# Block turns and loads by halves, filter taps a step ahead, later first exponentials, selection spread in the ninth step

### What is the reference?

```python
def _rec_attn(x):                       # for each head: two keys and values a token
    q, k, v = (silu(causal_conv(x @ W)) for W in (Wq, Wk, Wv))      # 4 taps a channel
    q, k = l2norm(q) / sqrt(Dh), l2norm(k)
    beta, g = 2 * sigmoid(x @ Wb), -exp(A_log) * softplus(x @ Wa + dt_bias)
    def step(state, inp):
        state = state * exp(g_t)
        for j in range(2):
            u = (v_t[j] - k_t[j] @ state) * b_t[j]
            state = state + outer(k_t[j], u)
        return state, q_t @ state
    o = scan(step, 0, tokens)
    return (rms_norm(o) * norm_w * silu(x @ Wg)) @ Wo

def _xattn(ctx, adj):
    sim = einsum('bnd,bmd->bnm', ctx @ Wq.T, ctx @ Wk.T) / 16
    threshold = top_k(sim, 76)[0][..., -1:]
    A = sigmoid(sim) * (sim >= threshold)
    return (1 - gamma) * adj + gamma * (A + A.T) / 2

def reference(x, ctx):                  # x: 4 x 256 x 256, 8 heads of 128, all float32
    x = x + _rec_attn(layernorm(x))
    x = x + _xattn(ctx, layernorm(x))
    return x + _moe(layernorm(x))       # base and 8 experts, top 2
```

### What was edited?

- Writes of blocks count on two semaphores, one for each half of the chunks, and the loads of blk go by halves: four of 128 KB for two of 256 KB. GpSimd still waits for all of them before it inverts.
- X1 is made by four transposes of eight chunks each for two of sixteen; each half of p32 waits for its own two.
- The taps of a head are copied at the end of GpSimd's step before (of heads 0 and 1 at the start).
- In steps 0 and 1 the two exponentials of stage A move from slots 7 and 2 to slots 10 and 8, their order is turned, and the table load by hand ahead of them goes.
- In step 8 the sigmoids move from slot 7 to slot 3, the rest of tile 6 from slot 5 to slots 1 to 3, the gamma values from slot 9 to slot 4, and tile 7 from slot 9 to slots 4 to 8 (ten operations) and behind slot 11 (ten).
- The tile of the mixing weights lies 416 elements further along.

```diff
--- before.py
+++ after.py
@@ -122,7 +122,7 @@
 
 
 SCALARS_AT = 3
-EXP_AT = {0: 7, 1: 2}
+EXP_AT = {0: 10, 1: 8}
 
 
 def items_at(place):
@@ -335,7 +335,8 @@
     p64_done = sem("p64_done")
     tt_done = sem("tt_done")
     tt_zero = sem("tt_zero")
-    a_out = sem("a_out")
+    a_out0 = sem("a_out0")
+    a_out1 = sem("a_out1")
     blk_in = sem("blk_in")
     inv_step = sem("inv_step")
     inv_done = sem("inv_done")
@@ -454,10 +455,13 @@
             for u in range(2):
                 sp.wait_ge(at_done, 8 * B.h + 4 * u + 4)
                 for q in range(BLOCKS if u == 0 else BLOCKS // 2):
-                    block_out(sp, u, q).then_inc(a_out, 16)
-            sp.wait_ge(a_out, 32 * BLOCKS * (B.h + 1))
-            for k in range(2):
-                sp.dma_start(blk[k * STEPS:(k + 1) * STEPS, :, :].rearrange("p r i -> p (r i)"), blocks).then_inc(blk_in, 16)
+                    block_out(sp, u, q).then_inc((a_out0, a_out1)[u], 16)
+            for u in range(2):
+                sp.wait_ge((a_out0, a_out1)[u], 16 * BLOCKS * (B.h + 1))
+                for k in range(2):
+                    at = STEPS // 2 * u
+                    sp.dma_start(blk[k * STEPS + at:k * STEPS + at + STEPS // 2, :, :].rearrange("p r i -> p (r i)"),
+                                 blocks[at:at + STEPS // 2, :]).then_inc(blk_in, 16)
 
         halves = sums.rearrange("(i p t) -> i p t", i=2, t=STEPS)
 
@@ -686,7 +690,7 @@
                 return
             if kind == "p32":
                 pe.wait_ge(at_done, 8 * h + 4 * n + 4)
-                pe.wait_ge(x1_done, 2 * h + 2)
+                pe.wait_ge(x1_done, 4 * h + 2 * n + 2)
             elif kind == "t32":
                 if n == 0:
                     pe.wait_ge(tt_odd, 8 * BLOCKS * (h + 1))
@@ -913,7 +917,6 @@
 
         def decays(A):
 
-            nc.scalar.preload_act_table_set(LN_EXP)
             act.wait_ge(ex_in, 32 * (A.h + 1))
             a(ex[:, :, :], ex[:, :, :], ACT.Exp).then_inc(ex_done, 1)
 
@@ -921,7 +924,7 @@
 
             act.wait_ge(at_done, 8 * B.h + 8)
             for q in range(BLOCKS // 2, BLOCKS):
-                block_out(act, 1, q).then_inc(a_out, 16)
+                block_out(act, 1, q).then_inc(a_out1, 16)
 
         def pair_decays(A):
 
@@ -1039,6 +1042,7 @@
             s = number(A, B, C, E)
             fill(FIRST)
             if A and s not in EXP_AT:
+                nc.scalar.preload_act_table_set(LN_EXP)
                 decays(A)
             if B:
                 keep_k(B)
@@ -1054,11 +1058,11 @@
                 if s == 0 and slot == SCALARS_AT:
                     scalar_values()
                 if slot == EXP_AT.get(s, -1):
+                    pair_decays(A)
                     decays(A)
-                    pair_decays(A)
                 if s == 1 and slot < 11:
                     context_copies(act, slot, slot + 1)
-                if s == HEADS and slot == 7:
+                if s == HEADS and slot == 3:
                     sigmoids()
                 if A and 2 <= slot:
                     silu(A, slot - 2)
@@ -1203,9 +1207,11 @@
             if B.h:
                 item_done(dve, "p32", B.h - 1, 1)
             tt = TT[B.par][:, :, :, :].rearrange("p b c n -> p (b c) n")
-            for g in range(2):
-                rows_ = slice(2 * g * NB, (2 * g + 1) * NB)
-                v.transpose(X1[rows_, :, :], tt[rows_, :, rows_]).then_inc(x1_done, 1)
+            for n in range(2):
+                ms = slice(n * BC // 2, (n + 1) * BC // 2)
+                for g in range(2):
+                    rows_ = slice(2 * g * NB, (2 * g + 1) * NB)
+                    v.transpose(X1[rows_, ms, :], tt[rows_, ms, rows_]).then_inc(x1_done, 1)
 
         def scan(C, slot):
             c, ph = slot // 3, slot % 3
@@ -1308,11 +1314,12 @@
                     topk(tiles[0], 0, 5 if A else 8)
                 if A and tiles and slot == 2:
                     topk(tiles[0], 5, 9)
-                if not A and tiles and slot == 5:
-                    topk(tiles[0], 8, 2 * ROUNDS)
-                if not A and tiles and slot == 9:
+                if not A and tiles and 1 <= slot <= 3:
+                    topk(tiles[0], 4 * slot + 4, 4 * slot + 8)
+                if not A and tiles and slot == 4:
                     gamma_parts()
-                    topk(tiles[1], 0, 2 * ROUNDS)
+                if not A and tiles and 4 <= slot <= 8:
+                    topk(tiles[1], 2 * slot - 8, 2 * slot - 6)
                 if s == HEADS + 1 and slot < TT_N:
                     mix_mask(slot)
                 if s == HEADS + 1 and 3 <= slot < 3 + TT_N:
@@ -1326,6 +1333,8 @@
                     if tiles:
                         topk(tiles[0], 9, 2 * ROUNDS)
                     norm_sum(A, 1)
+            if not A and tiles:
+                topk(tiles[1], 10, 2 * ROUNDS)
             fill(LAST)
             if C:
                 out_gate(C)
@@ -1339,12 +1348,11 @@
         pool.wait_ge(masks_in, 16)
         pool.wait_ge(small_in, 160)
 
-        def start(A):
-            h = A.h
-            if not isinstance(h, int) or h >= 2:
-                if some(30 * (h - 1)):
-                    pool.wait_ge(conv_step, 30 * (h - 1))
-            g.tensor_copy(cwh[A.par][:, :, :].rearrange("p a k -> p (a k)"),
+        def taps(h):
+
+            if h >= 2:
+                pool.wait_ge(conv_step, 30 * (h - 1))
+            g.tensor_copy(cwh[h % 2][:, :, :].rearrange("p a k -> p (a k)"),
                           cw[:, :, :, :].rearrange("p h a k -> p h (a k)")[:, h, :]).then_inc(cwh_done, 1)
         def norm(A):
 
@@ -1425,7 +1433,7 @@
         def invert(B):
 
             n = 3 + 2 * (NB - 1) - 1
-            pool.wait_ge(blk_in, 32 * (B.h + 1))
+            pool.wait_ge(blk_in, 64 * (B.h + 1))
             for j in range(NB - 1):
                 r, k = j // 2 + 1, NB - 1 - j
                 step_term = term[:, 0:r * k].rearrange("p (r i) -> p r i", i=k)
@@ -1439,9 +1447,9 @@
             if B and B.h:
                 clear(B)
                 unit(B)
-            if A:
-                start(A)
             if A and A.h == 0:
+                taps(0)
+                taps(1)
                 clear(A)
                 unit(A)
                 differences(0)
@@ -1458,6 +1466,8 @@
                 norm(A)
                 scalars(A)
                 q_decay(A)
+                if 1 <= A.h < HEADS - 1:
+                    taps(A.h + 1)
                 if A.h < HEADS - 1:
                     differences(A.h + 1)
 
@@ -1531,7 +1541,7 @@
     prev_w = wgu[:, WAYS - 2, :, :].rearrange("p k n -> p (k n)")
     third_w = wgu[:, WAYS - 3, :, :].rearrange("p k n -> p (k n)")
     simb = last_w[:, 0:2048].rearrange("p (n m) -> p n m", n=TT_N)
-    t["simb"], t["am"] = simb, prev_w[:, 0:2048].rearrange("p (n m) -> p n m", n=TT_N)
+    t["simb"], t["am"] = simb, prev_w[:, 416:416 + 2048].rearrange("p (n m) -> p n m", n=TT_N)
     xn2 = third_w[:, 0:2048].rearrange("p (n m) -> p n m", n=TT_N)
 
     f_mv = sem("f_mv")
```

### What does the profiler show before the change?

One profiled execution on the slowest core, in us unless ns is written; L12 is line 12 of the kernel. 1 busy time (PEld: TensorE's weight loads), 2 busy tenths in 40 slices (PEclk: granted clock), 3 DMA queues, 4 the chain that ended last, 5 costly groups with the idle time before them and its releaser, 6 DMA issues. The chain is left out here.

```text
span 939.8 us, 16187 instructions
## 1 busy us (share of the span) xinstructions
PE 841.2 (90%) x5500; PEld 610.6 (65%) x5501; DVE 519.8 (55%) x1259; ACT 422.1 (45%) x929; POOL 344.9 (37%) x654
## 2 busy tenths in 40 slices
PE   4767999899999999999999876975999999999992
PEld 3333486686786776866867765864667667676761
DVE  3664638778887897887888655466411111111113
ACT  2656757456655656656666234213222222222220
POOL 1127466357368456564673480003420000000015
PEclk9879969879989899799899777796999999999997
DMA  7504133123150141141201301009673100110104
GB/s 187 141 25 111 23 85 90 24 59 67 24 121 5 38 109 21 31 98 24 56 19 24 89 2 29 2 1 366 238 241 109 33 24 32 33 33 22 33 24 128
DMA packets 107362, 66.30 MB, mean 71 GB/s; under 512 B 64864, under 2 KB 98720, under 8 KB 107296
## 3 DMA queue, kind: packets, MB, share of 16 engines
q1 hardware_dynamic: 99904, 59.52, 24.0%
q0 software_dynamic: 1536, 4.20, 1.5%
q10 hardware_dynamic: 5856, 1.73, 0.8%
HBM read 50.84 MB, written 14.58 MB: 70 GB/s over the span
## 5 line engine op out<-in xcount | busy, mean ns | idle before, releaser
L1129 DVE SCALAR_TENSOR_TENSOR y<-bank,cwh,y 128x510 f32<-128x510 f32 (+2 forms) x240 | 177.1, 743 | 57.9 <-ACT y L883 53.7
L633 PE MATMUL bank<-xnT,wbuf 128*128 128x512 f32 x320 | 163.0, 635 | 7.3 <-DVE y L1129 7.3
L1668 PE MATMUL bank<-f_wgu,f_xgT 128*128 x368 | 118.8, 466 | 0.0
L1946 DVE TENSOR_TENSOR f_act<-f_sg,bank 128x352 f32<-128x352 f32 x62 | 32.2, 521 | 143.8 <-PE bank L1668 141.5
L1433 POOL TENSOR_TENSOR term<-inv,blk 128x126 f32<-128x126 f32 (+22 forms) x248 | 87.8, 354 | 57.9 <-DMA blk<-a_blocks 39.1
L1785 ACT ACTIVATE f_sg<-bank 128x352 f32<-128x352 f32 x62 | 28.7, 464 | 161.1 <-PE bank L1668 152.7
L633 PEld LDWEIGHTS bank<-xnT,wbuf 128*128 128x128 f32 x320 | 57.9, 199 | 66.4 <-issue 53.8
L2021 POOL DMA_INDIRECT f_back<-slots_y,f_slot x16 | 15.4, 963 | 231.5 <-DMA slots_y<-f_yb 224.9
L1436 POOL TENSOR_TENSOR inv<-inv,term 128x126 f32<-128x126 f32 (+22 forms) x248 | 91.5, 369 | 19.4
L1713 PE MATMUL bank<-f_wdn,f_actT 128*128 (+1 forms) x372 | 91.5, 388 | 1.0 <-ACT f_actT L1798 0.8
L1668 PEld LDWEIGHTS bank<-f_wgu,f_xgT 128*128 128x128 f32 x368 | 66.2, 190 | 36.8 <-issue 7.6
(11 more groups left out here) (209 smaller groups left out, 1537.4 us busy)
## 6 DMA issues: line engine op xcount, KB each, us to landing
f_wgu<-in_exp_gu SPq DMA_DIRECT2D x8, 1408.0 KB, 9.7
f_wdn<-in_exp_dn SPq DMA_DIRECT2D x8, 640.0 KB, 10.5
dr<-sums SPq DMA_DIRECT2D x16, 256.0 KB, 4.5
ex<-sums SPq DMA_DIRECT2D x16, 256.0 KB, 4.5
blk<-a_blocks SPq DMA_DIRECT2D x16, 256.0 KB, 4.0
slots_x<-oT SPq DMA_DIRECT2D x24, 128.0 KB, 1.9
f_xg<-slots_x SPq DMA_DIRECT2D x24, 128.0 KB, 2.0
slots_y<-f_yb SPq DMA_DIRECT2D x23, 128.0 KB, 1.7
```

Of the source, the lines that this page charges most:

```text
L633: last = mm(bankA[p % 2][:, :], wbuf[A.par][:, kt, wblk, :], xnT[:, kt, (p % 2) * 512:(p % 2 + 1) * 512], start=kt == 0, stop=kt == 1)
L1129: v.scalar_tensor_tensor(out=y[p % 2][:, :, k:], in0=src[:, :, 0:SEQ - k], scalar=cwh[A.par][:, cb, 3 - k:4 - k], in1=y[p % 2][:, :, k:], ...
L1668: last = mm(gu[c][:, 0:FFH], xt[:, k, :], wgu[:, e, k, at:at + FFH], start=k == 0, stop=k == 1)
L1946: v.tensor_tensor(av[:, par, half * FFH:(half + 1) * FFH], sg[:, half, :], gu[2 * half + 1][:, 0:FFH], ALU.mult).then_inc(f_act, 1)
```

### How fast was the old version?

| | |
|---|---|
| time, median of 3 runs (lowest to highest) | 931.01 us (930.3 to 936.16) |
| profiled execution: own time, span | 941.6 us, 939.8 us |
| granted TensorE clock, mean of the profile | 0.905 |
| busy TensorE, VectorE, ScalarE, GpSimd | 841.2, 519.8, 422.1, 344.9 us |
| stretch 455 to 521 us (step 7): TensorE, VectorE busy, clock | 64.52, 55.34 us, 0.91 |
| stretch 521 to 595 us (step 8): TensorE, VectorE busy, clock | 56.49, 38.49 us, 0.73 |
| load of blk, 256.0 KB, issue to landing | 4.0 us, 16 times |
| ScalarE waits for the filter taps in the first 160 us | 3.1 us in 2 waits, the longest 2.0 |

### What was predicted before the run?

TensorE's nearly gapless instructions bound the inner steps, so savings elsewhere count only where it waits. Terms: 5 + 1 + 3.5 + 2 + 0.5 = 12 us, so 919 us, 910 to 929 in 8 cases of 10.

### What happened to the run time?

Change in run time: -1.6%.

The changed kernel took 921.52 us (median of 20 runs, 908.58 to 930.17), the kernel before beside it 934.56 us (20 runs, 929.43 to 940.68). The ratio is 0.9835, 95% interval 0.9806 to 0.9865; the medians are 13.0 us apart, the means of all runs 11.9 us (9.1 to 14.9 when the runs are resampled). The profiled execution took 919.34 us with a span of 917.5 us and a mean clock of 0.916; that of before had a span of 939.8 us and 0.905, so the 22.3 us between the two profiles are more than the change gave.

What follows compares the result with a forecast made beforehand.

Steps and rivals of the forecast that it cites:

- three places: Selection in the ninth step 5 us, blocks by halves 1 + 3.5 us, exponentials of the first two steps 2 us.
- the taps: Two early steps: copying taps ahead of time removes a wait of ScalarE, 0.5 us on the path.
- The selection in the ninth step: Eighth tile's selection runs whole ahead of the block transposes; spreading it lets them begin near 570.7, not 575.75: 5 us.
- the faster scan: Ninth step: the scan may get faster but then waits for the inversion, which stays the limit; counted as nothing.
- Loading and transposing by halves: Loads: 1 us off each GpSimd wait; transposes: first product 0.7 us sooner; 1 us in ninth step, 3.5 from other waits.
- The exponentials: First two steps: exponentials and table loads holding ScalarE some 4.6 us are moved, not removed: 2 us gained.
- The strongest way to the other side: First two steps: both 4.6 us exponential blocks land whole on the path, ninth step gives back only 3: 937 us.
- 13.1 us in five waits: TensorE's waits for the block transposes in five steps, longest 7.4; of the other 5.7 us the forecast took 3.5.

### Why was the prediction right, and which terms were off?

The forecast was 919 us, 12 us less than before, from three places and the taps. Measured are 921.5 us and 13.0 us less by medians, 11.9 by the means of all runs, 15.4 by the ratio (934.56 times 0.0165, interval 12.6 to 18.1). **The cause is that three delays ahead of TensorE became shorter, each in a few steps and none in the inner ones: the ninth step went from 70.7 us, or 73.5 in the profile before, to 66.1 (selection and halves), the second lost 2 us (halves) and the first 2 us or more (exponentials).** With the loads and transposes of blocks left whole, the gain was 7.9 us instead of 13.0; with the exponentials left in place, 9.9; with the selection alone moved on the kernel before, 5.7, of which the trace shows 3.7 in the ninth step. Taken alone, halves, selection and exponentials gave 6.0, 5.7 and 1.2 us by medians, and 3.8, 4.9 and 1.7 by means, where single intervals of this size hold zero or nearly so; that each acts where it does is shown by the lengths of the steps.

Much of the scatter is the clock. An estimate from every run's time and mean granted clock (one straight line with a common slope, 6.7 us for 0.01 of clock, through the runs of each kernel and the 52 of the kernel before beside the experiments; the runs lie 2.2 us about it) gives at equal clock: the changed kernel 10.2 us faster than before (9.0 to 11.3); halves, exponentials and selection alone 5.9, 3.9 and 3.3 (each within 1.4); all but the halves 6.4, all but the exponentials 8.6. So by this estimate halves, exponentials and selection each gain, and they overlap: together they give less than their 13.1 us added up. What of the measured 13.0 us goes beyond 10 would be the clock's, by chance or through the change; which of the two is not shown.

That the forecast came so close is in part luck: the terms of the selection and the taps were too high, errors within the term of the halves offset each other, and it was counted from 931.0 us, where 20 runs gave 934.6.

- **The selection in the ninth step, forecast 5 us.** Right in kind: the block transposes stood behind the selection and now wait for the inversion, and begin 6.5 us after the start of its last operation for 10.5 to 11.75 us. The size was 3.7 us alone, and 4.6 us beside the halves (70.68 to 66.1 us): the profile before had a ninth step of 73.5 us, where runs with the same code in that step had 70.7 to 70.8, and I took the size from that one execution. That the faster scan would count for nothing held: TensorE waits 9.03 us there.
- **Loading and transposing by halves, forecast 1 us in the ninth step and 3.5 us out of the other waits for the transposes.** The sum, 4.5 us, is near the 5 to 6 measured by medians (3 to 4 by means), but the terms were read wrongly. The load saves 1.8 us a step, not 1, and not for the reason given, that half as much is left to land: 128 KB land in 2.7 us, 256 KB in 4.0, but issuing four loads takes 2.36 us in the ninth step where two took 1.13, which uses that up. What is saved is the wait for the last writes: the first halves are issued 0.04 us after SyncE's last write where whole loads were issued after 1.92. The transposes save 0.53 us, not 0.7: a half takes 0.43 us where a whole took 0.70, so TensorE starts 1.04 us after the first begins instead of 1.58. And the waits of the kernel before outside the ninth step were almost all in the second and third step, 1.39 and 3.21 us; in the five steps after them they were 1.1 us together. So the gain is in the steps that wait for the inversion: by the profiles of four kernels with halves and four without, 2.0 us in the second step (65.4 to 63.4 us in the mean), 0.8 us in the ninth, and in the third from nothing to 6 in single executions (67.9 to 65.3 in the mean), 6 where TensorE was also spared a stretch at half clock. In the ninth, 1.8 and 0.5 us became 0.8 because the chunk matrices to be loaded were ready only 8.2 to 8.6 us into the step, where TensorE was at half clock, for 6.8 to 6.9 in three profiles without halves, where it was at full clock. The five inner steps got nothing: 64.7 us before, 64.3 after, and the difference is one step at a higher clock.
- **The exponentials, forecast 2 us.** Right in size as far as the runs tell (1.2 us alone and 3 beside the rest by medians). The block of 4.6 us, two table loads of 1.28 us among them, stood ahead of squares that the norms need in the first step; behind the last copy out of the projections it costs less: some 2.3 us in executions whose first 64 products took 2.05 us, 5 in those where they took 3.62. The strongest way to the other side, that both blocks land whole on the path, didn't come: in the second step TensorE is ahead of the inversion and waits either way. (Its 937 us, 931 plus 9.2 less 3, also left out whatever the halves and the taps give.) The Trainium skill, "ScalarE: Activation LUTs", section "What ACT_TABLE_LOAD costs", gives 1283 ns for a load and 1380 ns for a drain beside it. The trace agrees on the first (1.28 us) and not on the second: the activation before ends 0.01 us ahead of the load, the next begins 0.02 us behind it, and the measurement decides.
- **The taps, forecast 0.5 us.** Nothing that is seen: with their copy left where it was, the changed kernel took 921.15 us. The wait of 2.0 us for them at the start of the second step was gone there too, because the move of the exponentials let GpSimd finish its first step sooner; with the exponentials alone moved on the kernel before it was gone as well. I had counted a wait that another part of the change removes.

By the Trainium skill, "DMA: Bandwidth & Descriptors", section "Anatomy of one DMA — SWDGE (gpsimd) path", a transfer issued on GpSimd's path has a fixed cost of about 2 us besides its bytes. The loads here go by SyncE's queue, so that figure is not theirs, but their time does not shrink with their bytes either: half the bytes took two thirds of the time, 2.7 us for 4.0.

### What carries over to other kernels?

Place a wait in its steps before pricing it: a sum over many steps (13.1 us in five waits) may sit in two or three, where something else ends last, while the steady steps, full of TensorE's own instructions, have none to give. Where two late arrivals meet at one instruction, as the selection and the inversion did, making one of them earlier alone gives nothing or only the difference: the halves gave nothing in the ninth step until the selection was away. And take the size of a term from more than one execution where the clock changes from one to the next.

### What did the runs show of the hardware that I had not expected?

The inner steps have two lengths, with the same instructions. Windows of one such step, of the changed kernel with whole loads and transposes and of the kernel before with the exponentials alone moved (window, us, busy TensorE, its weight loads, VectorE, ScalarE and GpSimd with instructions, clock, DMA share, GB/s):

```profile
374.82:436.20 61.38, 59.63 (x526) 43.60 (x524) 53.42 (x125) 40.46 (x83) 37.99 (x78) 1.00 0.26 57
```

```profile
318.37:383.04 64.67, 63.65 (x525) 47.98 (x524) 53.50 (x123) 40.76 (x83) 37.96 (x77) 0.92 0.25 53
```

At a granted clock of 1.00 (2.4 GHz throughout) the step takes 61.4 us, at 0.92 64.7. The clock is 1.00 in the middle of both. In most steps it falls to half (1.2 GHz) at the seam of two steps, where TensorE works through short products of 32x32 and 64x64 with waits of 0.2 to 0.4 us for ScalarE's copies between them, and comes back during or after the pair products, which take 6.6 to 8.2 us then instead of 6.4 from first to last. The same two executions at the end of the step before (same columns and order; the first at full clock, the second at half):

```profile
369.40:374.82 5.42, 4.98 (x80) 4.51 (x80) 5.04 (x15) 4.44 (x7) 5.42 (x6) 1.00 0.01 3
```

```profile
313.00:318.37 5.37, 5.37 (x56) 5.25 (x54) 4.96 (x8) 1.90 (x4) 5.37 (x6) 0.50 0.04 12
```

The short waits are there in both executions, and TensorE counts as busy for most of both stretches, so neither tells when the clock falls; why it does is open. In one profiled execution the five inner steps stayed at or near full clock (0.98 to 1.00), in the others one at most came near it (0.95 to 0.98) and was 0.8 to 2.4 us shorter. Five times 3.3 us is 16 us, more than the whole change gave, and time and clock go together: of the 20 runs of the changed kernel the two fastest (908.6 and 912.8 us) had a mean clock of 0.930 and 0.927, the slowest (930.2 us) 0.904. So only many runs, or step lengths compared within one level of the clock, could price the parts.
